# One load of the expert number for each tile on TensorE and on VectorE, in the expert stage of a mixture-of-experts layer

### What is the reference?

```python
def _moe_forward(x, Wr, br, W1, b1, W2, b2):      # D = 512, F = 256, E = 8, K = 2
    logits = xf @ Wr + br
    probs = jax.nn.softmax(logits, axis=-1)
    vals, idx = jax.lax.top_k(probs, K)
    cw = (jax.nn.one_hot(idx, E, dtype=x.dtype) * vals[..., None]).sum(axis=1)
    def body(acc, params):
        W1e, b1e, W2e, b2e, cwe = params
        h = jax.nn.relu(xf @ W1e + b1e)
        y = h @ W2e + b2e
        return (acc + cwe[:, None] * y, None)
```

### What was edited?

On TensorE the register that the first products of a tile load is kept under the tile's phase (0 to 7) and used again by the second products of that tile one turn later, apart from phase 0, where it is loaded again. On VectorE the register loaded for the bias is used again by `sum_rows` in the same turn. No other instruction is changed.

```diff
--- before.py
+++ after.py
@@ -2357,8 +2357,10 @@
 
             @block.tensor
             def _(e):
+                held = {}
+
                 def first_products(t, s):
-                    n = expert(e, t)
+                    n = held[s] = expert(e, t)
                     e.wait_ge(f_hb.sem, f_hb.freed(t))
                     e.wait_ge(f_zl.sem, f_zl.after(t))
                     for c in range(C):
@@ -2376,7 +2378,7 @@
                     mm.then_inc(f_tz.sem, 1)
 
                 def second_products(t, s):
-                    n = expert(e, t)
+                    n = held[s] if s else expert(e, t)
                     e.wait_ge(f_hl.sem, f_hl.after(t))
                     e.wait_ge(f_yo.sem, f_yo.freed(t))
                     for m in range(HC):
@@ -2434,7 +2438,7 @@
                                     ALU.subtract).then_inc(f_zl.sem, 1)
 
                 def sum_rows(t, s):
-                    n = expert(e, t)
+                    n = held[s]
                     e.wait_ge(z_in.sems[s], z_in.after(t, s))
                     e.scalar_tensor_tensor(out=ZX[s][:, D:2 * D],
                                            in0=e2b_rows[:, bass.ds(n, 1), :].rearrange("p e n -> p (e n)"),
```

### What did one profiled run look like?

How to read it: one execution, slowest core, us unless ns; L and a number is a source line. 1 busy time by engine, 2 the same in 40 slices (tenths; PEclk the granted TensorE clock), 3 DMA queues, 4 the chain that set the end, 5 groups by cost and what they waited for, 6 DMA issues and landing times. The chain is left out here.

```text
span 3350.8 us, 49802 instructions
## 1 busy us (share of the span) xinstructions
PE 2842.3 (85%) x11444; PEld 1862.5 (56%) x11445; DVE 2230.0 (67%) x3560; ACT 601.4 (18%) x1069; POOL 2284.7 (68%) x2884
## 2 busy tenths in 40 slices
PE   5869999989888939968888988888888686799898
PEld 2438888745467727743433433343343584687687
DVE  9945555476576537857777777777776568566566
ACT  1003333201111113310000000000000343233233
POOL 0077777588888877757777777777777783565565
PEclk7979999999989969989999999999999556899999
DMA  2414444465566454447777767777777673576564
GB/s 101 132 50 154 154 150 153 145 217 198 206 211 215 164 204 132 134 149 217 220 212 218 219 209 218 213 223 212 217 224 181 216 256 100 175 260 230 163 196 145
DMA packets 283792, 619.17 MB, mean 185 GB/s; under 512 B 57671, under 2 KB 62800, under 8 KB 283625
## 3 DMA queue, kind: packets, MB, share of 16 engines
q0 software_dynamic: 120416, 316.67, 31.9%
q1 hardware_dynamic: 135656, 249.51, 21.9%
q10 hardware_dynamic: 27552, 51.39, 4.2%
HBM read 461.65 MB, written 161.39 MB: 186 GB/s over the span
## 5 line engine op out<-in xcount | busy, mean ns | idle before, releaser
L212 POOL DMA_INDIRECT rec_d<-rec,to x782 | 886.8, 1134 | 229.3 <-issue 226.0
L1598 POOL DMA_INDIRECT gathered<-y_d,from x834 | 793.4, 951 | 234.0 <-issue 219.6
L1629 PE MATMUL PA<-gathered,onehot 128*128 128x512 f32 x1668 | 831.2, 632 | 80.2 <-DMA gathered<-y_d,from 67.2
L1721 DVE TENSOR_TENSOR agg<-agg,PA 128x512 f32 x834 | 571.9, 686 | 222.8 <-PE PA L1629 145.8
L1629 PEld LDWEIGHTS PA<-gathered,onehot 128*128 128x128 f32 x1668 | 303.2, 198 | 517.8 <-issue 261.4
L1708 DVE TENSOR_TENSOR onehot<-PC,row_f 128x768 f32<-128x768 f32 x139 | 132.3, 952 | 82.5 <-PE PA L1629 82.5
L2433 DVE TENSOR_TENSOR ZLm<-PTZm,ZHm 128x512 fp32r<-128x512 f32 x112 | 77.4, 691 | 151.2 <-ACT ZHm L2411 151.2
L2366 PE MATMUL PHm<-e_hi,ZHm 128*128 x448 | 137.6, 307 | 4.8 <-DVE ZLm L2433 4.5
L2330 POOL DMA_INDIRECT ZX<-zx_d,from_m x112 | 111.0, 991 | 28.2 <-issue 19.3
L2366 PE MATMUL PHm<-e_hi,ZLm 128*128 x448 | 126.2, 282 | 0.0
L2366 PE MATMUL PHm<-e_lo,ZHm 128*128 x448 | 126.1, 281 | 0.0
(11 more groups left out here) (448 smaller groups left out, 6772.8 us busy)
## 6 DMA issues: line engine op xcount, KB each, us to landing
Qc<-q_d SPq DMA_DIRECT2D x14, 1792.0 KB, 17.1
Kc<-k_d SPq DMA_DIRECT2D x14, 1792.0 KB, 10.5
gathered<-y_d,from POOLq DMA_INDIRECT x834, 3.8
xn_d<-XN SPq DMA_DIRECT2D x49, 256.0 KB
q_d<-Q SPq DMA_DIRECT2D x49, 256.0 KB, 2.0
k_d<-K SPq DMA_DIRECT2D x49, 256.0 KB
v_d<-V SPq DMA_DIRECT2D x49, 256.0 KB, 2.0
XNc<-xn_d ACTq DMA_DIRECT2D x49, 256.0 KB, 5.6
```

The source lines that it names most:

```text
L212: e.indirect_dma_start(dest, bass.IndirectOffsetOnAxis(to[s][0:rows, j:j + 1], 0), rec[s][0:rows, 2 * j:2 * j + 2], None).then_inc(scat.se ...
L1598: e.indirect_dma_start(gathered[s][j][:, :], None, y_d, bass.IndirectOffsetOnAxis(from8[s][:, j:j + 1], 0))\
L1629: e.matmul(PA[j][:, :], onehot[s][:, j, :], gathered[s][j][:, :], start=True, stop=True)\
L1721: e.tensor_tensor(rows, rows, PA[j][:, :], ALU.add).then_inc(f_add.sem, 1)
```

### How long did it take before?

| what | value |
|---|---|
| time, median of 3 runs | 3356.68 us |
| lowest and highest run | 3346.35 and 3356.74 us |
| span of the profiled execution | 3350.8 us |
| TensorE busy, whole span | 2842.3 us (85%) |
| VectorE busy, whole span | 2230.0 us (67%) |
| second products of the expert stage, first to last start | 2883.2 to 3343.0 us |
| busy in 2960 to 3000 us (40 us) | TensorE 39.15, VectorE 27.35, ScalarE 13.78, GpSimd 24.25 us |
| granted TensorE clock and DMA in those 40 us | 1.00 of full speed; 263 GB/s |

### What happened to the run time?

The edit hardly moved the run time (-0.28%).

| | before | after |
|---|---|---|
| median of 11 runs each | 3350.41 us | 3340.59 us |
| lowest and highest | 3346.35 and 3356.74 us | 3337.49 and 3347.27 us |
| span of the profiled execution | 3350.8 us | 3342.2 us |
| first to last bias addition of the expert stage, from the timelines | 460.6 us | 450.5 us |

The kernel became faster by 9.8 us: the ratio is 0.9972, with an interval from 0.9963 to 0.9981. The three early runs of before had a median of 3356.68 us, above the 3350.41 us of all eleven. In the two traces the expert stage is shorter by 10.1 us, and the whole span by 8.6 us, so the gain lies where the change acts.

What follows compares the result with a forecast made beforehand. Two loops, VectorE with ScalarE and TensorE's matmul rows, were taken to share one pace of 3.91 us a tile. From a ceiling of 0.20 us, about 0.12 us over some 95 tiles gave 11 us: 3345 us, between 3333 and 3358 us.

Steps and rivals of the forecast that it cites:

- its two mechanisms: Two removed loads: TensorE's in the gap before the second products, VectorE's between low rows and row sum; both loops shorten together.
- "within 0.3%": Outcome class for the whole kernel: time within 0.3% of before, chance 0.42.
- the class that was thought more likely: Outcome class for the whole kernel: faster by over 0.3%, chance 0.52.
- VectorE's price, 0.16 to 0.20 us exposed a tile: Between low rows and row sum on VectorE: the removed load's cost, from 0.12 us idle and about 0.08 us overlap.
- TensorE's load in the gap ahead of the second products: Between the transposes and second products on TensorE: a removed load lies in the 0.20 us gap, little of it hidden.
- 0.12 us won for some 95 tiles: Expert tiles: about 0.12 us of the 0.20 us ceiling won in some 95 undisturbed tiles, 11 us.
- operand addresses and TensorE's columns: Limits on each tile's gain: addresses still worked out from the register, TensorE not much below its columns; about 0.12 us remains.
- More waiting for gathered rows, the way to the other side: Transposes' 30.9 us wait grows, say by 22 us, as gathers and scatters collide: 3368 us; slower had chance 0.06.

### Why was the prediction right, and which of its steps missed?

The prediction was 3345 us in a range of 3333 to 3358 us, a gain of 11.7 us on the 3356.68 us known then. Measured were 3340.59 us and, against a before of 3350.41 us over more runs, a gain of 9.8 us. Direction and size held; one of its two mechanisms did not. The range is wide: it also held the time of before as it was then known. The ratio gives a gain of 0.28%, with an interval from 0.19 to 0.37%, so it fell just inside "within 0.3%", which had the chance of 0.42, and not in the class that was thought more likely.

**The main cause.** The gain comes from VectorE's load. In the kernel before, a closed loop on VectorE and ScalarE (bias addition, relu, high rows, low rows, row sum, outputs, low hidden part) set the pace at 3.91 us a tile, and the load of the expert number ahead of the row sum stood in it, between low rows and row sum. Without it that step fell from 0.78 to 0.61 us. With the VectorE part of the change alone the turn was 3.85 us and the kernel took 3342.52 us against 3352.24 us, ratio 0.9975 (0.9965 to 0.9985), where the whole change gave 0.9972 (0.9963 to 0.9981).

**VectorE's price, 0.16 to 0.20 us exposed a tile: right.** It was read from 0.12 us of idle time and 0.08 us of lost overlap, and measured 0.17 us. That is not what a load costs. Made twice ahead of the row sum, it added 0.90 us a tile to that step among the tiles of the second choice, 1.13 us among those of the first, and 97.5 us to the kernel. If the first load is as long as the second, between 0.7 and 1.0 us of it had been hidden (an estimate, 0.90 and 1.13 less 0.17), most of it under the low rows and the handover to the next instruction. The Trainium skill, in "Perfetto Trace Analysis", section "Sequencer Loop", says that engine instructions are pushed into a queue while a control instruction is executed by the sequencer itself. By that rule a load hides only behind what is queued ahead of it, and the trace agrees: with the low rows ahead of it the first load added only 0.17 us, and the second, with nothing more queued ahead, 0.90 to 1.13 us.

**TensorE's load in the gap ahead of the second products: wrong.** The prediction saw 0.20 us between the last transpose and the second products and laid it to the load that TensorE makes there. With the TensorE part of the change alone, that load gone in seven tiles of eight, the gap was still there (0.60 against 0.62 us from the first transpose) and the kernel took 3348.83 us against 3352.24 us, ratio 0.9995 (0.9986 to 1.0004). The second products started 0.13 us after VectorE's low hidden part ended, as they did with 0.14 us before and 0.13 us after the whole change. The wait for VectorE made the gap, and the gap shrank to 0.43 us from the first transpose only when VectorE came sooner.

**0.12 us won for some 95 tiles: the product was near, the factors were not.** The usual turn fell by 0.06 to 0.07 us, and one in eight, the second turn of a loop body, by 0.19 us (4.07 to 3.88 us); the first turn of a body fell only from 4.36 to 4.33 us. Over the ten full loop bodies, eight turns fell from 31.92 to 31.30 us, 6.2 us in all. The stage is shorter by 10.1 us in the traces; the other 3.9 us lie in the turns at the beginning and the end of the two choices. So more turns gained than the 95, and each less than 0.12 us. That the product came out near is luck: it was put together from two loads of which only one counted, and its limit was not the one that holds.

**What stopped it at 3.85 us: another reason than the one given.** The prediction named operand addresses and TensorE's columns. It was a second closed loop, through TensorE, with TensorE's other load in it, the one ahead of the first products that the change keeps. From the end of relu through the hidden transposes and this load to the first products took 1.00 us, and with it that loop is 3.85 us long: bias addition to relu 0.52, relu 0.51, then 1.00, first products 1.51, back to the bias addition 0.31. With that load issued ahead of the wait for relu, the 1.00 us fell to 0.80 us, the turn to 3.74 us and the kernel to 3335.28 us, ratio 0.9954 (0.9941 to 0.9968). TensorE's columns were not the limit: it did the same matmuls in the shorter turn.

**More waiting for gathered rows, the way to the other side: it did not come with this change** (32.2 us against 30.9 us in the stage). With TensorE's load issued early, short waits for gathered rows appear, 2.0 us in all between 2910 and 3080 us and 2.6 us between 3135 and 3300 us, but the turns of the second stretch, apart from the first of each loop body, still took 3.73 to 3.75 us. The first choice gained only 0.2 us in eight turns by the early load, the second 0.8 us. In half of the turns of the first choice VectorE's bias addition came late, up to 0.76 us after the low hidden part where 0.33 us is usual, although TensorE's first products were done. VectorE's register load ahead of it may be the cause; that was not tried.

**What the profile had hidden.** In the kernel before, TensorE was busy for 39.15 of 40 us and the chain of waits of 3000 to 3040 us gave it nearly everything, 39.9% for the first products and 37.1% for the second. It was not the bound. The Trainium skill says in "Perfetto Trace Analysis", section "Identifying the Most-Contended Engine", that matmul busy share is not a good measure of how close a kernel is to roofline, since matmuls are pipelined; this case agrees, as the turn fell from 3.91 to 3.74 us with the same matmuls at the same granted clock (1.00).

Left open: why the first turn of each loop body takes 4.32 to 4.38 us in the kernels with one load or none ahead of the row sum, where the others take 3.73 to 3.92 us, the second turn up to 4.07 us (in the first turn the first products come 1.45 us or more after the end of relu and not 1.00 us), and whether the TensorE part adds anything. The traces hint at 0.1 us in eight turns, some 1 to 2 us in all: 31.92 to 31.83 us with VectorE's load kept, 31.41 to 31.30 us with it gone. The times, 3340.59 us for the whole change and 3342.52 us for the VectorE part, are too near to tell.

### What carries over to other kernels?

Find the closed loop of steps that adds up to a whole turn, start to start, before pricing a removed instruction; an engine with a third of its time idle can set the pace, and an engine shown as 98% busy need not. Ask for a register load where it stands: here it cost nothing behind long queued work and was exposed behind a wait, so load early, ahead of the wait, or keep the register. When the step that was shortened shows more than the turn does, look for the second loop, and see which of its loads or waits can move.

### What did the runs show of the hardware that I had not expected?

A second load of a number from SBUF into a register added 0.90 to 1.13 us a tile to VectorE's instruction stream, more than the row sum of 128x512 numbers behind it takes (0.75 us). I had estimated 0.4 to 0.7 us from how much of the first one showed. It added the larger figure among the tiles of the first choice, where that run moved 205 GB/s (2910 to 3080 us), and the smaller among those of the second, where it moved 159 GB/s (3200 to 3240 us); whether the traffic is the reason was not tried.
